# Folded weights behind the scans, and the last half image as two units of 256 tokens

**Profile.** How to read it: one execution, slowest core, us unless ns; L and a number is a source line. 1 busy time by engine, 2 the same in 40 slices (tenths; PEclk the granted TensorE clock), 3 DMA queues, 4 the chain that set the end, 5 groups by cost and what they waited for, 6 DMA issues and landing times. The chain is left out here.

```text
span 912.4 us, 11641 instructions
## 1 busy us (share of the span) xinstructions
PE 745.0 (82%) x3174; PEld 430.2 (47%) x3174; DVE 748.3 (82%) x1248; ACT 712.3 (78%) x929; POOL 667.6 (73%) x524
## 2 busy tenths in 40 slices
PE   2521435678999899879997999889998997999997
PEld 1100111135555555645555555555555555566765
DVE  1298999999999999999999989999999999702211
ACT  2575656779999899988999989889999998355432
POOL 1189999989887989797987898788889988701000
PEclk9755556669999999989999999989999999999999
DMA  6576666646565638473847576565656483100000
GB/s 260 151 247 218 206 223 226 187 154 215 174 208 178 217 120 281 126 232 103 270 150 215 169 236 187 144 218 168 220 177 227 143 266 136 36 1 0 13 1 12
DMA packets 81665, 153.14 MB, mean 168 GB/s; under 512 B 9536, under 2 KB 9536, under 8 KB 81216
## 3 DMA queue, kind: packets, MB, share of 16 engines
q1 hardware_dynamic: 81600, 152.41, 51.6%
HBM read 143.96 MB, written 4.19 MB: 162 GB/s over the span
## 5 line engine op out<-in xcount | busy, mean ns | idle before, releaser
L531 PEld LDWEIGHTS PD<-W,hm 128*128 128x128 f32 x2048 | 253.3, 194 | 91.9 <-issue 76.5
L513 PE MATMUL PU<-tn,W 128*128 128x512 f32 x512 | 263.1, 620 | 29.3 <-ACT hm L693 29.1
L724 POOL TENSOR_TENSOR h<-h,CR 128x512 f32<-128x512 f32 x192 | 254.1, 1329 | 30.6 <-DVE carry L892 18.0
L531 PE MATMUL PD<-W,hm 128*128 128x128 f32 x2048 | 261.6, 280 | 9.0 <-DVE acc L993 5.3
L733 POOL TENSOR_TENSOR yacc<-yacc,h 128x512 f32<-128x512 f32 x192 | 254.1, 1323 | 8.1
L693 ACT ACTIVATE hm<-PU,vec 128x512 f32<-128x512 f32 x256 | 172.0, 687 | 78.4 <-PE PU L513 76.3
L640 ACT ACTIVATE a<-dt,vec,negA 128x512 f32<-128x512 f32 x256 | 194.4, 804 | 5.3 <-DVE h L885 4.6
L555 ACT ACT_TABLE_LOAD x149 | 191.2, 1283 | 2.7
L867 DVE TENSOR_TENSOR S<-U,BR 128x512 f32<-128x512 f32 x256 | 167.1, 685 | 3.4 <-DMA BR<-rows 1.4
L513 PEld LDWEIGHTS PU<-tn,W 128*128 128x128 f32 x512 | 85.9, 194 | 113.6 <-ACT hm L693 69.1
L993 DVE SCALAR_TENSOR_TENSOR acc<-PD,wts,acc 128x128 f32<-128x128 f32 x256 | 71.6, 342 | 70.9 <-PE PD L531 70.9
(11 more groups left out here) (115 smaller groups left out, 773.1 us busy)
## 6 DMA issues: line engine op xcount, KB each, us to landing
BR<-rows SPq DMA_DIRECT2D x256, 256.0 KB, 5.0
CR<-rows SPq DMA_DIRECT2D x256, 256.0 KB, 4.7
W<-in_w SPq DMA_DIRECT2D x2, 2048.0 KB, 12.9
taps<-xn SPq DMA_DIRECT2D x16, 128.8 KB, 2.3
taps<-xn SPq DMA_DIRECT2D x16, 128.5 KB, 2.4
X<-in_x SPq DMA_DIRECT2D x8, 256.0 KB, 4.2
rows<-bc SPq DMA_DIRECT2D x16, 128.0 KB, 2.3
x<-in_x SPq DMA_DIRECT2D x8, 256.0 KB, 4.9
```

Of the source, the lines that this page charges most:

```text
L513: nc.tensor.matmul(PU[i % 2][:, :], W1[:, e, c * P:(c + 1) * P], tn[:, q, :], start=True, stop=True)\
L531: last = nc.tensor.matmul(PD[:, s * P:(s + 1) * P], hm[:, (FC * e + c) % NM, s * P:(s + 1) * P], W2[:, FC * e + c, :], start=c == 0, stop= ...
L724: nc.gpsimd.tensor_tensor(h[:, at, :], h[:, at, :], CR[:, k % RING, i % BLOCK, :], ALU.mult)\
```

**Timings so far.**

- time, median of 3: 916.48 us (916.45 to 918.66)
- profiled execution: 914.23 us, span 912.4 us
- PE busy: 745.0 us (82%)
- DVE busy: 748.3 us (82%)
- ACT busy: 712.3 us (78%), of it 149 table loads, 191.2 us
- POOL busy: 667.6 us (73%)
- chain that ended last: PE 13% of the span (PD at line 531 6%, PU at line 513 5%), all else 1% or less
- mean granted clock of TensorE: 0.905

**Computes.**

```python
x = x + conv_branch(ln_c(x))            # x: 4 images, 128 channels, 1024 tokens, float32
t = tokens(x)
t = t + moe(ln_t(t))

# conv_branch: LayerNorm, four groups of 32 channels, each through a Mamba block
h = a_t * h + b_t                       # 16 states for each of 4 * 64 channels, over 1024 tokens
y = einsum('bdn,bn->bd', h, c_t)
y = (y + xc * D) * silu(z)
yn = layernorm(y @ W_outp.T, g_norm1, b_norm1)
yn = gelu(yn @ W_fc1.T + b_fc1) @ W_fc2.T + b_fc2
xi = yn + skip_scale * xs               # xs: the normed input of the group
v = einsum('bchw,oc->bohw', xi, W_out) * scale + shift   # batch norm folded to scale and shift
branch = silu(v)

# moe: 8 experts, top 2 by gate; every expert is computed and weighted
for e in range(8):
    out = out + w_dense[:, e:e+1] * (gelu(xf @ W1[e] + b1[e]) @ W2[e] + b2[e])
```

**Patch.** Weights are folded once, in unit 0: the batch norm's scale into `Wo` (`WoS`), `fc2` times `WoS` into `WF` for each group, `skip * WoS` into `skipWo`, `g_norm1` into `fc1g`, and the biases into `shift` and `bfc1`. The steps `skip`, `yn` (ScalarE), `xi`, `acc` (VectorE), `Wo` and `b2w` (TensorE) go; `fd` gains one matmul over `xn`, and the experts' bias `b2` is one matmul ahead of the turn. Units now have a size of their own: seven of 512 tokens and two of 256. All loops over units are unrolled in one sorted list for each engine, with the places in the table new, and semaphores counted by stage. `NH` (scan outputs that GpSimd reads) goes from 3 to 5, `xn` from 2 to 3 buffers, `wT` from 1 to 2.

```diff
-HALVES = HW // T
-UNITS = B * HALVES
+BUFS = 2
+XBUFS = 3
+SIZES = [[512, 512], [512, 512], [512, 512], [512, 256, 256]]
-        X:0.855 T0:11.731 rows0:13.809 ...          (all five tables are replaced)
+        X:-86.2907 T0:-77.423 rows0:-74.4235 ...
+START = [25.15187, 57.22909, 89.29411, 121.34115, 153.44448, 185.49899, 217.52229, 249.52294, 281.53595]
+STRETCH = [1.00293, 0.99822, 0.99846, 0.99899, 1.00054, 1.00009, 0.99942, 0.99857, 0.99882]
+def order_of(engine):
+    steps = [(START[un.n] + STRETCH[un.n] * float(entry.split(":")[1]), -un.n, entry.split(":")[0])
+             for entry in TABLE[engine].split() for un in UNITS if un.has(entry.split(":")[0])]
+    return [(UNITS[-n], name) for _, n, name in sorted(steps, key=lambda step: step[:2])]
...
-        NA, NG, NH = 8, 2, 3
+        NA, NG, NH = 8, 2, 5
...
                 elif name == "fd":
                     pe.wait_ge(*made(un, f"gf{G - 1}"))
                     for k in range(G):
-                        last = nc.tensor.matmul(G1[:, :], m("fc2", at=k * P, width=P), hf[:, k, :],
-                                                start=k == 0, stop=k == G - 1)
-                    last.then_inc(on(name), 1)
-                elif name == "Wo":
-                    pe.wait_ge(*made(un, "xi"))
-                    nc.tensor.matmul(G1[:, :], m("Wo"), xi, start=True, stop=True).then_inc(on(name), 1)
+                        nc.tensor.matmul(G1[:, 0:w], WF[:, k, :], hf[:, k, 0:w], start=k == 0, stop=False)
+                    nc.tensor.matmul(G1[:, 0:w], skipWo[:, :], xn[:, un.x, HALO:HALO + w], start=False, stop=True)\
+                        .then_inc(on(un, name), 1)
...
-                elif name == "b2w":
-                    pe.wait_ge(*made(un, "wTev"))
-                    for s in range(SUB):
-                        last = nc.tensor.matmul(G1[:, s * P:(s + 1) * P], wT[0:E, s * P:(s + 1) * P],
-                                                m("b2", rows=E), start=True, stop=True)
...
                 elif name == "turn":
                     pe.wait_ge(*made(un, f"cb{E - 1}"))
-                    for s in range(SUB):
-                        last = nc.tensor.transpose(PD[:, s * P:(s + 1) * P], acc[:, q, s * P:(s + 1) * P], m("ident"))
+                    pe.wait_ge(*made(un, "wTev"))
+                    nc.tensor.matmul(PD[:, 0:w], m("b2", rows=E), wT[0:E, q, 0:w], start=True, stop=False)
+                    for s in range(un.sub):
+                        last = nc.tensor.matmul(PD[:, s * P:(s + 1) * P], acc[:, q, s * P:(s + 1) * P], m("ident"),
+                                                start=False, stop=s == un.sub - 1)
...
-            def skip(un):
-                nc.scalar.activation(xskip[:, un.half, :], xn[:, un.half, HALO:HALO + T], ACT.Identity, bias=v("bfc2"),
-                                     scale=v("skip")).then_inc(on("skip"), 1)
...
-                elif name == "yn":
-                    nc.scalar.activation(yc[:, :], yc[:, :], ACT.Identity, bias=v("b1"), scale=v("g1"))\
-                        .then_inc(on(name), 1)
...
-                elif name == "xi":
-                    nc.vector.tensor_tensor(xi, xskip[:, q, :], G1[:, :], ALU.add).then_inc(on(name), 1)
...
-                if name == "acc":
-                    nc.vector.tensor_copy(acc[:, q, :], G1[:, :]).then_inc(on(name), 1)
...
+                        if e:
+                            last = nc.vector.scalar_tensor_tensor(acc[:, q, cols], PD[:, cols], wts[:, q, s, e:e + 1],
+                                                                  acc[:, q, cols], ALU.mult, ALU.add)
                         else:
+                            last = nc.vector.tensor_scalar(acc[:, q, cols], PD[:, cols], wts[:, q, s, e:e + 1], None,
+                                                           ALU.mult)
```

More of the change, by code:

```diff
@@ L107 @@
[L107 to L111, removed]
+        xc:-75.4488 fold0:-70.3844 fold2:-69.0718 fold4:-68.5984 xs0:-67.3244 w0:-63.1236 dtt0:-61.864 zs0:-59.5233
@@ L119 @@
-        y26:64.978 y27:65.003 g29:65.961 y28:67.41 g30:67.595 y29:67.632 g31:67.81 y30:68.316 y31:68.529 ysq:71.579
-        yr:72.247 x1:83.084 tsq:85.921 tn:89.319
-    """,
-}
[L125 to L136, removed]
+        sq:-74.7639 xr:-71.5297 c0:-62.4179 g2:-55.4663 g1:-53.8015 y1:-52.6674 g3:-52.6391 y2:-51.9328 y3:-50.7921
@@ new lines, with __init__, follows, has @@
+        y27:-25.4505 g29:-24.7003 y28:-24.3093 g30:-24.2589 y29:-24.1159 g31:-23.9564 y30:-23.7647 y31:-23.5512
+        ysq:-19.6448 yr:-17.645 x1:-2.9494 tsq:-2.157 tn:-0.1916
+    """,
+}
+START = [25.15187, 57.22909, 89.29411, 121.34115, 153.44448, 185.49899, 217.52229, 249.52294, 281.53595]
+STRETCH = [1.00293, 0.99822, 0.99846, 0.99899, 1.00054, 1.00009, 0.99942, 0.99857, 0.99882]
+class Unit:
+    def __init__(self, n, image, at, size):
+        self.n, self.image, self.at, self.size, self.q, self.x = n, image, at, size, n % BUFS, n % XBUFS
+        self.first, self.last = at == 0, at + size == HW
+        self.sub = size // P
+    def follows(self, k):
+        return self.n >= k
+    def has(self, name):
+        if name[:4] == "fold":
+            return self.n == 0
+        if name[0] == "k":
+            return not self.last
+        if name == "halo":
+            return self.n < sum(len(sizes) for sizes in SIZES) - 1
+        if name[:2] == "dn":
+            return int(name[4]) < self.sub
+        return True
@@ L144, with stage_of, __init__ @@
 INNER["halo"] = []
+INNER["fold2"] = ["scales", "WoS", "skipWo", "fc1g"]
+INNER["fold3"] = [f"WF{_k}" for _k in range(G)] + ["fold3"]
+INNER["fold4"] = ["WF", "shift", "fold4"]
 INNER |= {f"k{_i}": [] for _i in range(TILES)}
-class Signal:
[L151 to L173, removed]
-def round_of(engine):
-    mine = [(at % PERIOD, int(at) // PERIOD, name) for at, e, name in STEPS if e == engine]
-    return [(window, name) for _, window, name in sorted(mine, key=lambda step: step[0])]
+STAGES = {
+    "front": "mean xc sq var lnv rs xr xn halo wx cv th xs xp bc dt ab mx ex ln w c wz dtt tz zs",
+    "fold": "fold",
[3 rows of a table added]
+}
+def stage_of(name):
+    if name == "xr" or name == "xn" or name == "xc" or name[:2] in ("xs", "xp"):
+        return "front"
+    bare = name.rstrip("0123456789") if name[:2] != "dn" else "dn"
+    return next(stage for stage, names in STAGES.items() if bare in names.split())
+class Signal:
+    def __init__(self, sem):
+        self.sem, self.value, self.said = sem, {}, 0
 def table_set(step):
@@ L188, in table_set @@
     return None
-def iterations(run):
-    for it in range(UNITS + WINDOWS - 1):
-        lags = [it - lag for lag in range(WINDOWS)]
-        run([Unit(n, n % HALVES, n // HALVES) if 0 <= n < UNITS else None for n in lags])
 def ring_prior(tiles, i, ring):
@@ L228, in build @@
         bn = sb("bn", 6)
+        shift = sb("shift", 1)
+        bfc1 = sb("bfc1", 1)
+        scales = sb("scales", P)
+        WoS = sb("WoS", P)
+        skipWo = sb("skipWo", P)
+        fc1g = sb("fc1g", P)
+        WF = sb("WF", G, P)
         X = sb("X", T)
@@ L232, in build @@
         fsq = sb("fsq", T)
-        xn = sb("xn", HALVES, HALO + T)
-        xskip = sb("xskip", HALVES, T)
+        xn = sb("xn", XBUFS, HALO + T)
         taps = sb("taps", PAIRS, HALO + T)
@@ L277, in build @@
         hm = sb("hm", NM, T)
-        acc = sb("acc", HALVES, T)
-        rows = nc.dram_tensor("rows", (HALVES, PAIRS, 2, 2, NS, T), F32, kind="Internal").ap()
+        acc = sb("acc", BUFS, T)
+        rows = nc.dram_tensor("rows", (BUFS, PAIRS, 2, 2, NS, T), F32, kind="Internal").ap()
         G0, G1 = bank("G0"), bank("G1")
@@ L299, in build, with on, kept @@
         for engine in (PE, DVE, ACTE, POOL):
-            for window in range(WINDOWS):
-                names = [name for at, e, name in STEPS if e == engine and int(at) // PERIOD == window]
-                events = [event for name in names for event in INNER.get(name, [name])]
-                if events:
-                    signal = Signal(sem(f"{engine}_{window}"), events)
-                    signals |= {event: signal for event in events}
-        def on(event):
-            return signals[event].on(event)
+            for un, name in order_of(engine):
+                signal = signals.get((engine, stage_of(name))) or Signal(sem(f"{engine}_{stage_of(name)}"))
+                signals[engine, stage_of(name)] = signal
+                for event in INNER.get(name, [name]):
+                    signal.value[un.n, event] = len(signal.value) + 1
+                    signals[un.n, event] = signal
+        def on(un, event):
+            signal = signals[un.n, event]
+            signal.said += 1
+            assert signal.value[un.n, event] == signal.said, (un.n, event)
+            return signal.sem
         def made(unit, event, back=0):
-            return signals[event].sem, signals[event].at(unit.n - back, event)
+            signal = signals[unit.n - back, event]
```

(153 more changed lines are left out.)

510 lines of the change are left out of this document (260 added, 250 removed), and 3 rows, old and new, of the table STAGES.

**Estimate beforehand.** The prediction took VectorE to bound the kernel while scans run and TensorE after the last scans; 916 - 9 - 7 - 8 = 892 us, called 890 us for shorter waits, 8 in 10 between 870 and 908.

**Outcome.** Faster: a run takes 2.5% less time than it did.

| | before | after |
|---|---|---|
| time, median | 917.57 us | 894.07 us (893.87 to 895.97) |
| ratio | | 0.9745, 95% interval 0.9717 to 0.9772 |
| span of the profiled execution | 912.4 us | 892.2 us |
| last 512 tokens' scans start | 696.4 us | 673.9 us |
| from there to the end | 216.0 us | 218.3 us |

A forecast was written before the change was run, and what follows sets the result against it.

The forecast's parts named there:

- While scans run, VectorE sets the pace, and only its work counts: Scan periods of the kernel before: VectorE, busy 93.29 of 98 us against TensorE's 89.51, was taken to set the time.
- table loads for the small units: Last 512 tokens cut in two: a second round of table loads, counted as a cost within the 205 to 213 us.
- Two passes of VectorE less, 9 us: Full units' scans: removing xskip's additions and acc's copies saves 1.35 us a unit, about 9 us over seven units.
- More scan outputs and a new order, 7 us: Full units: recovers part of VectorE's 4.7 us idle a period, counted as 1 us a unit, 7 us.
- The last half in two units, 8 us, as 205 to 213 us would replace 217: From the last 512 tokens' scans to the end: two smaller units take 205 to 213 us, not about 217; 8 us saved.
- the 180 us of matmuls at tail speed: From the last 512 tokens' scans to the end: about 217 us before held some 180 us of matmuls at tail speed.
- work of TensorE was only moved: Last part: unit 6's experts run beside the last unit's scans, but this only moves TensorE's work; no separate size.
- it bounds the small units' periods: Scan periods of the two small units: they become bound by TensorE; no separate size given.
- The way to 935 us: small units that take a whole period each: Last part: fixed order gives two 98 us periods instead of one of 105, about 935 us; slower overall had chance 0.08.

**Why the total was forecast well and the parts were not.**

The main cause of the gain is the new order of steps, and in it the fewer table switches of ScalarE. With the changed kernel's last image as two full units again (898.6 us, 125 table loads), putting 24 loads of 1.28 us back, so that there are as many as before, gave 917.3 us, the time of the kernel before (ratio 0.9991, 0.9971 to 1.0012). Put together by medians, from the kernel before at 917 us: folded weights in the old order cost 8 us (925.2); the new order, with as many loads, takes 8 us off (917.3); its 24 fewer loads take 18.6 us off (898.6); the split takes 4.5 us off (894.1). These parts hold for this sequence alone. The four spared passes of a unit, put back into the new order without the split, also cost 9 to 11.6 us, so the fold has a share in what the new order gains, and another sequence would divide the 23 us in another way.

- **Forecast 890 us (870 to 908), measured 894.07.** The direction and the size held, but by parts that made up for each other: table loads that the sum left out against a split that it priced too high. That it came within 4 us is in part luck.
- **While scans run, VectorE sets the pace, and only its work counts.** This step was too narrow. VectorE was indeed busy 464 of 483 us over five full units. But ScalarE was busy 450 of them, and with a fixed order on every engine its work was paid for too: 30.8 us of table loads put into the new order cost 17.5 to 18.6 us, about 0.6 us for each us. The forecast counted table loads for the small units only, though they were 191 us of ScalarE before, and five full units lost 18 of their 100.
- **Two passes of VectorE less, 9 us.** The size fits, but is not shown for them alone: two such passes a unit and two of ScalarE, put together into the new order with nothing that waits for them, cost 11.6 us by the medians, 9 by the ratios. The forecast had nothing for ScalarE's two. In the old order the kernel with folded weights was 8 us slower than the kernel before; there the saved passes were eaten by waits between TensorE, ScalarE and VectorE around the experts, each some 8 us longer over five units.
- **More scan outputs and a new order, 7 us.** This term was far too small, and it mixed two things. Going back from 5 outputs to 3 in the old order moved the time by 0.9 us, within its uncertainty. The order was worth 26.6 us with the folded steps (925.2 against 898.6). It was reckoned as idle time of VectorE won back; what the new order did was spare table loads and TensorE's stop at the start of each period, 2.7 to 3.0 us in the kernel before and followed by some 3 to 7 us at the lower level of its granted clock.
- **The last half in two units, 8 us, as 205 to 213 us would replace 217.** This term was too large, and the failed step in it is the 180 us of matmuls at tail speed. The trace had TensorE busy 203 of those 216 us, so there were only 13 us to win. The changed kernel takes 218.3 us for this part, 81 and 66 us beside the scans of the two small units and 71 after them, with TensorE busy 209. Against the same kernel without the split it is 4.5 us of the whole time. The mechanism was right: work of TensorE was only moved, and it bounds the small units' periods, as forecast (80.5 of 81 us, 64.4 of 66).
- **The way to 935 us: small units that take a whole period each.** They did not: 81 and 66 us in the new order. Yet the split can lose, as this way had it: in the old order with folded weights it took the kernel from 925.2 to 940.2 us, with periods of 84 and 77 us and 20 more table loads.

Of the table switch, the Trainium skill, "ScalarE: Activation LUTs", section "What ACT_TABLE_LOAD costs", gives about 1283 ns for the load and about 1380 ns more for a drain with every switch to another set. This trace agrees with the first, 1283 ns on average over all 141 loads. The second does not show here: all 141 loads together have 2.6 us of idle time ahead of them, and in the stretch below the activation behind a load starts 1.29 us after the load did. The timeline of ScalarE in the changed kernel (start, duration):

```profile
439.04 1.28 ACT L591 ACT_TABLE_LOAD   x1
440.33 5.75 ACT L677 ACTIVATE a<-dt,vec,negA 128x512 f32<-128x512 f32 x8
```

Still open: how the 8 us that the folded steps lose in the old order divide, and what the folding with its shorter dependencies is worth in a new order beyond the price of its passes. One part of the loss is seen: with the experts' bias matmuls gone, TensorE's stop at the start of a period is one of 3.8 to 4.6 us where it had been 2.7 to 3.0 us, and from the start of the last scans to the end the mean granted clock is 0.97 (220.3 us) where it had been 1.00 (216.0 us). What the falls of the clock cost by themselves no run shows. An attempt to undo the folding in the new order took 1004.9 us, since steps placed by hand held up one engine after another; it told only that misplaced steps cost more than the work they bring.

**What to carry to other kernels.**

Where four engines are each over 85% busy and each runs a fixed order, ask what every one of them spends, the second and third busiest too, and count its switches: an order that groups what uses one table can be worth more than a fold of weights. Then look for the longest single stop of TensorE in a period and read its granted clock behind it: here it stood behind decays and a table load in ScalarE's order. Judge a change of steps together with an order fitted to it, as the kernel with the fold lost 8 us in the old order. Before cutting the last piece of work smaller, read how busy the engine that sets the end already is from the start of that piece on; as long as its work stays the same, its idle time is all there is to win.

**What the runs showed of the hardware.**

A table load of the set that is already loaded took the full 1283 ns, in 23 of 23. An up matmul of 256 columns took half of one of 512 where nothing held it up (four records in 0.87 us against two in 0.86 us). TensorE's granted clock was at its lower level, 0.50, from 404 to 408 us of the kernel before, behind a stop of 2.97 us, and stayed full behind one of 2.73 us at 695.9 us. Elementwise work did not halve: a scan with carry went from 1267 to 738 ns, a decay on ScalarE from 804 to 590, as these rows of the last part of the changed kernel show:

```profile
L924 DVE TENSOR_TENSOR_SCAN h<-a,carry,S 128x256 f32<-128x256 f32 x48 | 35.1, 738 | 2.9 <-ACT a L677 2.5
...
L677 ACT ACTIVATE a<-dt,vec,negA 128x256 f32<-128x256 f32 x64 | 34.0, 590 | 0.2
```
